# Reciprocal square roots as one GpSimd power in a delta-rule attention and FFN kernel

## Chip, cores and metric

The kernel runs on the 8 cores of one Trainium2 chip; each core takes two of the 16 sequences and no core talks to another. The metric is the device time of the slowest core, in microseconds. VectorE, ScalarE, GpSimd, TensorE and SyncE (DMA issue only) of a core work side by side and wait for each other by semaphores.

## The reference, cut to what matters

```python
x = hidden                                        # (16, 512, 128)
xn = x * rsqrt(mean(x*x) + 1e-6) * ln1
q = l2norm(silu(xn @ Wq)); k = l2norm(silu(xn @ Wk))   # per head of 8: x * rsqrt(sum(x*x) + 1e-6)
v = silu(xn @ Wv); beta = sigmoid(xn @ Wb)
for t in range(512):                              # 16 heads, state S of 8 x 8
    S += beta_t * k_t (v_t - S k_t)^T;  o_t = S q_t
h = x + o @ Wo
h = h + (silu(y @ Wg) * (y @ Wu)) @ Wd            # y = h * rsqrt(mean(h*h) + 1e-6) * ln2
z = layernorm(x + h)                              # (z - mean) / sqrt(var + 1e-5)
out = layernorm(z + fp8(z) @ W8^T + bias)         # fp8(z): z rounded to e4m3
```

## The kernel before

A core cuts its 512 steps into 8 tiles of 64 steps x 2 sequences (128 rows) and these into six segments of 1, 1, 2, 2, 1, 1 tiles (`SEG_TILES`). A tile has 8 chunks of 8 steps, so the segments have 8, 8, 16, 16, 8, 8 of the 64 chunks.

**Before the scan.** For each segment ScalarE squares x with an accumulated row sum (L574, into `ssx`), VectorE makes the root `rsx` of it (`norm_x`, one call for segments 0 and 1, one for 2 to 5), ScalarE scales x (L565), TensorE transposes and projects it (L383, L395), ScalarE applies silu and tanh. DMAs move q, k, v and beta to 128 lanes (`raw`), with few steps per lane: 16 per lane in the segments of one tile, 32 in those of two (`lane_tokens`). ScalarE squares q and k there (L622), and VectorE's `norm_qk` sums the squares (L924, two reductions), makes the roots `rs` of q and k together (32 or 64 columns), and multiplies k's root by beta (L928, `rsb`). The rows are then scaled by the roots (`make_rows`, L264), the products of all pairs of steps in a chunk are made (L277) and summed, and a triangular solve (L288, L291) turns a chunk's rows into ones the scan can use. VectorE does this for segment 0 (`first_products`, `first_solve`), with `norm_qk(1)` running beside it; GpSimd does it for segments 1 to 5 (`pairs`, `solve_rows`).

**The scan.** VectorE runs the 64 chunks in order, five dependent instructions each: product with the state (L989, `ws`), reduction (L994, `nu`), copy (L996), product (L1000, `dn`), scan (L1005, `states`). After the first product, the copy, the second product and the scan it calls `next(beside, None)`: one step of the background.

**The background** is a generator over `plan`, a hand-written list of (chunk from which on, stage, segment). At most two stages of different segments run at once; each round gives each running stage one step, which is one VectorE instruction with, if need be, a wait in front. Behind the scan (chunk 64) a second stage joins only if its entry is marked BESIDE. VectorE takes its instructions in program order, so a wait of one stage holds up the other. Stages: NORM_QK (`norm_qk`), READ_0 and READ_1 (read-outs of segments 0 and 1), NORM_H (`norm_h`, the root before the FFN), GATED_0/1 (gate times up), NORM_1 and NORM_2 (`layernorm` with which = 0 and 1: statistics L1060, aggregation L1064, root, shift L1073), QUANTISE (the fp8 rounding). Read-outs of the other segments are GpSimd's (`read_outs`), in an order written out at the end of its program, between `pairs` and `solve_rows` of later segments.

**The root** is `rsqrt`: eight VectorE instructions (L839 to L858), seven of them dependent on one before: scale and epsilon, a guess by integer arithmetic on the bits, and a polynomial polish.

ScalarE and TensorE follow the segments in a fixed order too: read-out selection (L435), attention output (L440, L447), y (L565), its transposition (L383), gate and up (L471), silu (L678), down (L482), first norm (L567, `w1`), the fp8 linear (L502), second norm (`yout`) and its store. For the last segment VectorE applies both norms itself (L1049, L1053).

Of the kernel before, what the change touches and what calls it, by code (L numbers as in the profile page):

```python
# [20 lines left out]
P = 128  # L21
# [20 lines left out]
D = 128  # L42
H = 16
# [22 lines left out]
DONE, BESIDE = object(), object()  # L66

# [41 lines left out]
def build():  # L109
# [20 lines left out]
    with ctx:  # L130
# [19 lines left out]
        def of_segs(name, size):  # L150
# [41 lines left out]

        banks = [psum(f"bank{i}") for i in range(8)]
# [23 lines left out]
                                                                      "yout_ok"))  # L217
        stored = [sem(f"stored{i}") for i in range(2)]
# [338 lines left out]
        def _(sc):  # L557
# [13 lines left out]
            def square_x(s):  # L571
                sc.wait_ge(x_in[s], 16)
                for m in range(TILE0[s], TILE0[s] + SEG_TILES[s]):
                    last = activation(x_squares[:, m, :], xa[:, m, :], ACT.Square, accum_out=ssx[:, m:m + 1])  # L574
                last.then_inc(ssx_ok, 1)
# [41 lines left out]
            def squares(s):  # L617
                n = lane_tokens(s)
                raw_arrived(sc, s)
                if s >= 2:  # L620
                    sc.wait_ge(norm_ok[s - 2], 1)
# [37 lines left out]
            def squares_of_h(s):  # L659
# [3 lines left out]
                for j in range(n):  # L663
                    last = activation(h_squares[b][:, j, :], hh[:, j, :], ACT.Square, accum_out=ssh[b][:, j:j + 1])
# [102 lines left out]
        def _(pool):  # L767
            tt = nc.gpsimd.tensor_tensor
            did, after = counter(pool, pool_done)

            def pairs(s):
                prod, nc_ = pprod[1], lane_chunks(s)
                pool.wait_ge(norm_ok[s], 1)
# [33 lines left out]

            for s in range(2):
                pool.wait_ge(qkvb_ok, 4 * (s + 1))
                to_pair_lanes(nc.gpsimd, s, BY_SP, TQ * NB, raw_by_pool[s])  # L810
            pairs(1)
# [14 lines left out]
            read_outs(LAST, 0, TQ - 1)  # L826

        @block.vector
        def _(dve):
# [78 lines left out]
            x_temps, qk_temps = temps("x", NT), [temps(f"qk{i}", 2 * max_lane) for i in range(2)]  # L908
            h_temps, ln_temps = ([temps(f"{name}{i}", MAX_M) for i in range(n)] for name, n in (("h", 2), ("ln", 4)))

            def norm_x(first, last):
                dve.wait_ge(ssx_ok, last)
                m = slice(TILE0[first], TILE0[last - 1] + SEG_TILES[last - 1])
                yield from rsqrt(rsx[:, m], ssx[:, m], m.stop - m.start, 1.0 / D, RMS_EPS, x_temps, rsx_ok)

            def norm_qk(s):
# [3 lines left out]
                if s >= 2:  # L920
                    dve.wait_ge(rows_ok[s - 2], 1)
# [278 lines left out]
```

## Time and profile before

| | us |
|---|---|
| median of 3 runs (lowest, highest) | 239.93 (238.69, 240.32) |
| profiled execution, span of its slowest core | 239.2 |
| spans of the 8 cores | 236.5 to 239.2 |
| VectorE busy, 721 instructions | 193.2 (81%) |
| GpSimd busy, 220 instructions | 117.8 (49%) |
| TensorE matmuls busy | 100.0 (42%) |
| ScalarE busy | 48.1 (20%) |

The profile is one execution, on its slowest core; its span goes from the first instruction to the last, and the median of the runs lies 0.7 us above it. The last instruction is the store of the last segment, issued at 237.27 us.

Times in the rows are microseconds from the start of the span. In a row of the timeline stand: start, duration, engine (PE is TensorE, DVE is VectorE, ACT is ScalarE, POOL is GpSimd), line, operation, tile written <- tiles read, their shapes (partitions x elements), how many instructions are merged, and in brackets the engine's idle time before it and what ended it. In a row of a stretch stand: the stretch, its length, and for each engine its busy time with the number of its instructions in brackets; then the granted TensorE clock, the share of DMA and GB/s. A "sum" row adds up stretches that are asked for together.

### The profile page before, as it was taken

To read this page: it belongs to the slowest core of one execution; us is meant where nothing else is said; L and a number is where in the kernel's file an instruction comes from. 1 tells how busy PE (TensorE), PEld (TensorE's weight loads), DVE (VectorE), ACT (ScalarE), POOL (GpSimd) and SP (SyncE) were. 2 spreads that over 40 slices of the span, in tenths; PEclk is the share of its full clock that TensorE was granted. 3 is DMA by queue.
4 is the path that set the end of the run, shared out by engine and by line. 5 is a ranking of instruction groups with operands and counts; after the bars stand their busy time and mean duration, and the time that the engine had idled before them with its cause. 6 is when DMAs were issued, how large, how long until landed. Compare 5 with 4: busy or idle time off the path is not lost.

```text
span 239.2 us, 3267 instructions; the slowest of 8 cores (236.5 to 239.2 us)
## 1 busy us (share of the span) xinstructions
PE 100.0 (42%) x428; PEld 82.6 (35%) x428; DVE 193.2 (81%) x721; ACT 48.1 (20%) x162; POOL 117.8 (49%) x220
## 2 busy tenths in 40 slices
PE   0166626752000500942263052055375881487720
PEld 0154517742000400832153052043363671276610
DVE  1343994999999999999989999889879999955663
ACT  3444250242000101200220012021014111313410
POOL 0041387298859883045878577865335446400000
PEclk9999795555555555575555557558955597558985
DMA  4922112331018400830000500060000000000000
GB/s 79 322 73 59 55 55 69 59 98 33 0 23 183 115 11 20 184 82 0 4 0 8 136 14 0 7 138 0 0 12 0 0 4 22 1 0 0 23 14 12
DMA packets 14182, 11.45 MB, mean 48 GB/s; under 512 B 7536, under 2 KB 12656, under 8 KB 14160
## 3 DMA queue, kind: packets, MB, share of 16 engines
q1 hardware_dynamic: 12960, 10.24, 17.8%
q10 hardware_dynamic: 1008, 0.80, 1.1%
q0 software_dynamic: 192, 0.20, 0.3%
q14 instruction: 18, 0.15, 0.2%
q8 instruction: 4, 0.07, 0.1%
HBM read 2.64 MB, written 0.52 MB: 13 GB/s over the span
## 4 chain that ended last, share of the span: by engine, by line
DVE 46%; issue 32%; PE 10%; DMA 4%; ACT 3%; DVEq 2%; SPq 1%; ACTq 0%
DVE states L1005 9%; DVE ws L989 5%; DVE nu L994 5%; DVE dn L1000 5%; DVE dn L996 3%; DMA xa<-x 3%; PE bank L482 2%; PE bank L435 2%; PE bank L471 1%; DVE own_qs L303 1%; PE bank L440 1%; DMA raw<-qkvb 1%; DVE osum L1025 1%; DVE act L1040 1%; SPq L334 1%
## 5 line engine op out<-in xcount | busy, mean ns | idle before, releaser
L1005 DVE TENSOR_TENSOR_SCAN states<-cs,dn 128x144 f32<-128x144 f32 x64 | 36.7, 574 | 3.9 <-issue 0.8
L303 POOL TENSOR_TENSOR qs<-states,kwq 128x256 f32<-128x256 f32 (+1 forms) x30 | 19.7, 676 | 35.8 <-DVE states L1005 35.8
L989 DVE TENSOR_TENSOR ws<-kwq,states 128x128 f32<-128x128 f32 x63 | 29.8, 473 | 4.4 <-DVE ws L957 1.1
L288 POOL TENSOR_TENSOR solve_tmp<-pair,rows 128x192 f32<-128x192 f32 (+10 forms) x35 | 20.9, 598 | 5.7 <-POOL pair L787 1.0
L291 POOL TENSOR_TENSOR rows<-rows,solve_tmp 128x192 f32<-128x192 f32 (+10 forms) x35 | 21.0, 599 | 5.0
L435 PE MATMUL bank<-osum,cs 128*128 128x64 f32 (+1 forms) x48 | 10.5, 394 | 25.3 <-DVE osum L1025 25.3
L1000 DVE TENSOR_TENSOR dn<-nu,kwq 128x128 f32<-128x128 f32 x64 | 20.6, 322 | 0.1
L994 DVE TENSOR_REDUCE nu<-ws 128x16 f32<-128x144 f32 x64 | 18.8, 294 | 1.5
L435 PEld LDWEIGHTS bank<-osum,cs 128*128 128x128 f32 x48 | 10.0, 308 | 25.8 <-issue 25.8
L482 PE MATMUL bank<-w2s,act 128*128 128x128 f32 x64 | 11.6, 334 | 14.8 <-DVE act L1040 14.8
L803 POOL TENSOR_TENSOR qs<-qs 128x128 f32<-128x128 f32 (+2 forms) x30 | 15.5, 517 | 4.3
L395 PE MATMUL bank<-xT,wqkvb 128*128 128x128 f32 (+1 forms) x48 | 15.4, 502 | 4.0 <-ACT xT L588 4.0
L471 PE MATMUL bank<-yT,wg 128*128 128x128 f32 (+1 forms) x48 | 14.5, 449 | 3.7 <-ACT yT L673 3.7
L996 DVE COPY dn<-states 128x16 f32<-128x16 f32 x63 | 16.0, 253 | 0.1
L482 PEld LDWEIGHTS bank<-w2s,act 128*128 128x128 f32 x64 | 10.3, 236 | 15.8 <-issue 15.7
L277 POOL TENSOR_TENSOR pprod<-rows 128x96 f32<-128x96 f32 (+10 forms) x35 | 14.4, 443 | 0.0
L395 PEld LDWEIGHTS bank<-xT,wqkvb 128*128 128x128 f32 x48 | 11.9, 323 | 6.7 <-issue 5.7
L471 PE MATMUL bank<-yT,wu 128*128 128x128 f32 (+1 forms) x48 | 13.3, 421 | 0.0
L471 PEld LDWEIGHTS bank<-yT,wg 128*128 128x128 f32 x48 | 11.2, 292 | 5.9 <-issue 5.1
L264 POOL TENSOR_TENSOR rows<-raw,rsb 128x128 f32<-128x128 f32 (+1 forms) x5 | 3.1, 619 | 19.3 <-DVE rsb L928 19.0
L383 PE MATMUL bank<-w1s,y 128*128 128x128 f32 x8 | 2.9, 420 | 22.8 <-ACT y L565 22.8
L440 PE MATMUL bank<-xa,w1s 128*128 128x128 f32 (+1 forms) x24 | 8.4, 443 | 8.8 <-ACT oT L657 7.8
(127 smaller groups left out, 269.3 us busy)
## 6 DMA issues: line engine op xcount, KB each, us to landing
kwq<-rows SPq DMA_DIRECT2D x8, 384.0 KB, 6.1
kwq<-rows SPq DMA_DIRECT2D x12, 192.0 KB, 3.6
raw<-qkvb SPq DMA_DIRECT2D x16, 64.0 KB, 2.4
w2s<-pack SPq DMA_DIRECT2D x1, 961.5 KB, 9.6
cs<-consts SPq DMA_DIRECT2D x1, 841.5 KB, 7.2
raw<-qkvb SPq DMA_DIRECT2D x26, 32.0 KB, 2.0
w1s<-pack ACTq DMA_DIRECT2D x1, 264.5 KB, 3.1
xa<-x SPq DMA_DIRECT2D x4, 64.0 KB, 4.4
```

The lines of the kernel that those rows point to most:

```text
L288: k = did(tt(t, coef, r[:, :, :, j:j + 1].broadcast_to(shape), ALU.mult))
L291: added = tt(r[:, :, :, j + 1:], r[:, :, :, j + 1:], t, ALU.add)
L303: return tt(dst[:, :, v].rearrange("p k (c i) -> p c k i", i=C), st, qq, ALU.mult)
L395: last = mm(bank[:, i * w:(i + 1) * w], wqkvb[:, which, :], cols(xT[s % 2], s), start=True, stop=True)
L435: last = mm(dst, select[:, b, v, :], osum_of(s)[:, v].rearrange("p (m t) -> p m t", t=TT), start=(v == 0), stop=(v == V2 - 1))
L471: last = mm(bank[:, i * w:(i + 1) * w], weights[:, c * P:(c + 1) * P], cols(yT, s), start=True, stop=True)
L482: last = mm(ps_z[:, j * P:(j + 1) * P], act[:, half, at:at + P], wd[:, c, :], start=False, stop=(j == n - 1 and c == FC - 1))
L989: tt(w[:, :, :, 0:DK], rows_w.rearrange("p k i -> p i k").unsqueeze(2).broadcast_to(shape), before.rearrange("p (v k) -> p v k", v=V2).uns ...
L994: V.tensor_reduce(nu[:], w, AX_X, ALU.add).then_inc(scan_ok, 1)
L996: V.tensor_copy(d[:, :, 0], before).then_inc(scan_ok, 1)
L1000: tt(d[:].rearrange("p (v k) i -> p v k i", v=V2)[:, :, :, 1:], nu[:].rearrange("p i v -> p v i").unsqueeze(2).broadcast_to(shape), rows_k ...
L1005: V.tensor_tensor_scan(states[s % 2][:, n].rearrange("p g i -> p (g i)"), keep, d[:].rearrange("p g i -> p (g i)"), 0.0, ALU.mult, ALU.add ...
```

## The change

The root becomes two GpSimd instructions, an addition of epsilon and one `tensor_tensor` with the operator `pow` and a column of -0.5. The factor 1/D moves into ScalarE's squares (`scale=ROOT_MEAN`). It replaces `rsqrt` for x (both calls), for q and k of all six segments (with the product by beta, which moves to GpSimd as well), for the h of the last segment, and for the LayerNorms (3, 1), (4, 0), (5, 0), (4, 1), (5, 1) of (segment, which). The roots of h of segments 0 to 4 and the other seven LayerNorms stay on VectorE. GpSimd takes the roots of x ahead of its raw transfers, that of q and k at the head of `pairs(s)`, and the late ones after all of its read-outs. In a late LayerNorm VectorE waits for GpSimd right behind the aggregation. NORM_H of segment 5 leaves the plan.

```diff
+LATE_ROOTS = ((3, 1), (4, 0), (5, 0), (4, 1), (5, 1))
...
-                    last = activation(x_squares[:, m, :], xa[:, m, :], ACT.Square, accum_out=ssx[:, m:m + 1])
+                    last = activation(x_squares[:, m, :], xa[:, m, :], ACT.Square, scale=ROOT_MEAN, accum_out=ssx[:, m:m + 1])
...
+            def root(dst, src, n, eps):
+                after(did(nc.gpsimd.tensor_scalar(src, src, eps, None, ALU.add)))
+                return tt(dst, src, minus_half[:, 0:1].broadcast_to([P, n]), ALU.pow)
+
+            def root_x(first, last):
+                pool.wait_ge(ssx_ok, last)
+                m = slice(TILE0[first], TILE0[last - 1] + SEG_TILES[last - 1])
+                root(rsx[:, m], ssx[:, m], m.stop - m.start, RMS_EPS).then_inc(rsx_ok, 1)
+
+            def root_qk(s):
+                i, n = s % 2, lane_tokens(s)
+                pool.wait_ge(norm_ok[s], 2)
+                if s >= 2:
+                    pool.wait_ge(rows_ok[s - 2], 1)
+                root(rs[i][:, 0:2 * n], ss[i][:, 0:2 * n], 2 * n, RMS_EPS).then_inc(root_ok[s], 1)
+                raw_arrived(pool, s)
+                pool.wait_ge(root_ok[s], 1)
+                tt(rsb[i][:, 0:n], rs[i][:, n:2 * n], raw_of(s)[:, 0, 3, :], ALU.mult).then_inc(root_ok[s], 1)
+
+            def late_root(s, which):
+                b, n = s % 2, SEG_TILES[s]
+                pool.wait_ge(aggr_ok, LATE_ROOTS.index((s, which)) + 1)
+                root(rsl[b][:, which, 0:n], mv[b][:, which, 0:n, 1], n, LN_EPS).then_inc(rsl_ok, 1)
+
             def pairs(s):
                 prod, nc_ = pprod[1], lane_chunks(s)
-                pool.wait_ge(norm_ok[s], 1)
+                root_qk(s)
+                pool.wait_ge(root_ok[s], 2)
...
+            root_x(0, 2)
+            root_x(2, NSEG)
             for s in range(2):
                 pool.wait_ge(qkvb_ok, 4 * (s + 1))
                 to_pair_lanes(nc.gpsimd, s, BY_SP, TQ * NB, raw_by_pool[s])
+            root_qk(0)
             pairs(1)
...
             read_outs(LAST, 0, TQ - 1)
+            pool.wait_ge(ssh_ok, NSEG)
+            root(rsh[LAST % 2][:, 0:1], ssh[LAST % 2][:, 0:1], 1, RMS_EPS).then_inc(rsh_ok, 1)
+            for s, which in LATE_ROOTS:
+                late_root(s, which)
...
                 for w in (1, 0):
-                    k = did(V.tensor_reduce(ss[i][:, w * n:(w + 1) * n], squares[:, w], AX_X, ALU.add))
-                    yield
-                after(k)
-                yield from rsqrt(rs[i][:, 0:2 * n], ss[i][:, 0:2 * n], 2 * n, 1.0, RMS_EPS, qk_temps[i])
-                tt(rsb[i][:, 0:n], rs[i][:, n:2 * n], raw_of(s)[:, 0, 3, :], ALU.mult).then_inc(norm_ok[s], 1)
-                yield
+                    V.tensor_reduce(ss[i][:, w * n:(w + 1) * n], squares[:, w], AX_X, ALU.add).then_inc(norm_ok[s], 1)
+                    yield
...
-                dve.wait_ge(norm_ok[0], 1)
+                dve.wait_ge(root_ok[0], 2)
...
-                after(k)
-                yield from rsqrt(rsl[b][:, which, 0:n], mv[b][:, which, 0:n, 1], n, 1.0, LN_EPS,
-                                 ln_temps[2 * b + which])
+                    aggregated = V.bn_aggr(mv[b][:, which, j, :], stats[b][:, which, j, :])
+                    if j < n - 1 or (s, which) not in LATE_ROOTS:
+                        k = did(aggregated)
+                    else:
+                        aggregated.then_inc(aggr_ok, 1)
+                    yield
+                if (s, which) in LATE_ROOTS:
+                    dve.wait_ge(rsl_ok, LATE_ROOTS.index((s, which)) + 1)
+                else:
+                    after(k)
+                    yield from rsqrt(rsl[b][:, which, 0:n], mv[b][:, which, 0:n, 1], n, 1.0, LN_EPS,
+                                     ln_temps[2 * b + which])
...
-            alone(norm_x(0, 2))
-            dve.wait_ge(rsx_ok, 1)
-            alone(norm_x(2, NSEG))
...
-                    (62, NORM_H, 4), (64, QUANTISE, 3, BESIDE), (64, GATED_0, 4), (64, NORM_H, 5),
+                    (62, NORM_H, 4), (64, QUANTISE, 3, BESIDE), (64, GATED_0, 4),
```

## Rows read from the trace of the kernel before

**Rows 1.** Busy time (and instructions) of each engine before, in, after the scan

```profile
0.00:41.00 41.00, 18.26 (x62) 14.34 (x62) 21.65 (x93) 15.71 (x57) 14.35 (x35) 0.91 0.38 103
...
41.00:209.00 168.00, 66.06 (x274) 54.72 (x273) 155.34 (x543) 26.01 (x85) 103.40 (x185) 0.58 0.18 41
...
209.00:239.20 30.20, 15.73 (x96) 13.56 (x94) 16.24 (x88) 6.43 (x21) 0.00 (x0) 0.73 0.03 10
```

**Rows 2.** Timeline of the start: VectorE's first root of x, ScalarE's scaling

```profile
5.37 0.17 DVE L839 TENSOR_SCALAR x_x<-ssx 128x2 f32<-128x2 f32 x1 [0.50 <-ACT x_squares L574]
...
9.91 0.68 ACT L565 ACTIVATE xn<-xa,rsx 128x128 f32<-128x128 f32 x2
```

**Rows 3.** Timeline of the start: roots and row products of segments 0 and 1

```profile
21.14 0.65 DVE L924 TENSOR_REDUCE ss<-sq 128x16 f32<-128x128 f32 x2 [3.93 <-ACT sq L622]
...
21.89 0.18 DVE L839 TENSOR_SCALAR qk_x<-ss 128x32 f32<-128x32 f32 x1
...
23.59 0.41 ACT L622 ACTIVATE sq<-raw 128x256 f32<-128x256 f32 x1
...
24.23 0.29 DVE L264 TENSOR_TENSOR rows<-raw,rsb 128x128 f32<-128x128 f32 x1
...
25.49 0.28 DVE L277 TENSOR_TENSOR pprod<-rows 128x112 f32<-128x112 f32 x1
...
27.58 0.97 DVE L945 TENSOR_REDUCE pair<-pprod 128x28 f32<-128x224 f32 x2
```

**Rows 4.** Sum over seven chunks with small background operations; a chunk with none

```profile
sum 13.02, PE 7.18 PEld 5.56 DVE 12.60 ACT 3.79 POOL 1.15; mean PE 1.03 PEld 0.79 DVE 1.80 ACT 0.54 POOL 0.16
...
159.59:161.48 1.89, 1.89 (x6) 1.44 (x6) 1.57 (x5) 0.60 (x1) 0.49 (x2) 0.50 0.57 180
```

**Rows 5.** Sum over the twelve chunks with nothing beside them

```profile
sum 28.04, PE 12.69 PEld 9.99 DVE 24.24 ACT 3.92 POOL 23.21; mean PE 1.06 PEld 0.83 DVE 2.02 ACT 0.33 POOL 1.93
```

**Rows 6.** Timeline: GpSimd's instruction and the scan step beside it; one without

```profile
79.50 1.04 POOL L288 TENSOR_TENSOR solve_tmp<-pair,rows 128x448 f32<-128x448 f32 x1 [0.20 <-POOL pair L787]
...
79.57 1.28 DVE L1005 TENSOR_TENSOR_SCAN states<-cs,dn 128x144 f32<-128x144 f32 x1
...
204.27 0.46 DVE L1005 TENSOR_TENSOR_SCAN states<-cs,dn 128x144 f32<-128x144 f32 x1
```

**Rows 7.** Timeline: GpSimd's products on 128 and 448 columns

```profile
27.79 0.45 POOL L264 TENSOR_TENSOR rows<-raw,rsb 128x128 f32<-128x128 f32 x1 [8.95 <-DVE rsb L928]
...
55.73 1.04 POOL L288 TENSOR_TENSOR solve_tmp<-pair,rows 128x448 f32<-128x448 f32 x1 [0.20 <-POOL pair L787]
```

**Rows 8.** Timeline: last read-out sum of segment 2 and TensorE's use of it

```profile
134.81 0.37 POOL L806 TENSOR_TENSOR osum<-qs 128x64 f32<-128x64 f32 x1
...
140.54 1.92 PE L435 MATMUL bank<-osum,cs 128*128 128x128 f32 x8
```

**Rows 9.** Timeline of the end

```profile
215.95 0.15 DVE L839 TENSOR_SCALAR h_x<-ssh 128x1 f32<-128x1 f32 x1 [0.89 <-ACT h_squares L664]
...
218.76 1.06 PE L482 MATMUL bank<-w2s,act 128*128 128x128 f32 x8
...
219.81 0.37 ACT L565 ACTIVATE y<-bank,rsh 128x128 f32<-128x128 f32 x1 [2.03 <-DVE rsh L858]
...
221.65 0.16 DVE L1073 SCALAR_TENSOR_TENSOR shift<-mv,rsl 128x2 f32<-128x2 f32 x1
...
221.96 0.81 ACT L567 ACTIVATE yout<-bank,shift,rsl 128x128 f32<-128x128 f32 x2 [0.96 <-DVE shift L1073]
...
227.77 0.37 DVE L1064 BATCH_NORM_AGGREGATE mv<-stats 128x2 f32<-128x6 f32 x2
...
230.31 0.41 DVE L1049 TENSOR_SCALAR w<-bank,mv,rsl 128x128 f32<-128x128 f32 x1
...
234.59 0.18 DVE L1064 BATCH_NORM_AGGREGATE mv<-stats 128x2 f32<-128x6 f32 x1
...
236.78 0.41 DVE L1053 TENSOR_SCALAR yout<-bank,mv,rsl 128x128 f32<-128x128 f32 x1 [0.18 <-DVE rsl L858]
```

More of the change, by code:

```diff
@@ L42 @@
 D = 128
+ROOT_MEAN = D ** -0.5
 H = 16
@@ L190, in build @@
         yout = two("yout", [P, MAX_M, D])
+        minus_half = sb("minus_half", [P, 1])
         banks = [psum(f"bank{i}") for i in range(8)]
@@ L217, in build @@
                                                                       "yout_ok"))
+        root_ok, aggr_ok, rsl_ok = per_seg("root_ok"), sem("aggr_ok"), sem("rsl_ok")
         stored = [sem(f"stored{i}") for i in range(2)]
@@ L620, in squares @@
                 if s >= 2:
-                    sc.wait_ge(norm_ok[s - 2], 1)
+                    sc.wait_ge(norm_ok[s - 2], 2)
                 activation(sq[s % 2][:, 0:DK * 2 * n].rearrange("p (d w t) -> p d w t", d=DK, w=2),
@@ L663, in squares_of_h @@
                 for j in range(n):
-                    last = activation(h_squares[b][:, j, :], hh[:, j, :], ACT.Square, accum_out=ssh[b][:, j:j + 1])
+                    last = activation(h_squares[b][:, j, :], hh[:, j, :], ACT.Square, scale=ROOT_MEAN, accum_out=ssh[b][:, j:j + 1])
                 last.then_inc(ssh_ok, 1)
@@ L806, in read_outs @@
                     tt(osum_of(s)[:, :, at], part[:, 0], part[:, 1], ALU.add).then_inc(osum_ok[s], 1)
+            after(did(nc.gpsimd.memset(minus_half[:], -0.5)))
+            root_x(0, 2)
+            root_x(2, NSEG)
             for s in range(2):
@@ L906, in temps @@
                 return [sb(f"{name}_{part}", [P, n]) for part in ("x0", "t", "w")]
-            x_temps, qk_temps = temps("x", NT), [temps(f"qk{i}", 2 * max_lane) for i in range(2)]
             h_temps, ln_temps = ([temps(f"{name}{i}", MAX_M) for i in range(n)] for name, n in (("h", 2), ("ln", 4)))
[L911 to L914, printed above, removed]
             def norm_qk(s):
@@ L920, in norm_qk @@
                 if s >= 2:
-                    dve.wait_ge(rows_ok[s - 2], 1)
+                    dve.wait_ge(root_ok[s - 2], 1)
                 squares = sq[i][:, 0:DK * 2 * n].rearrange("p (d w t) -> p w t d", d=DK, w=2)
                 for w in (1, 0):
-                    k = did(V.tensor_reduce(ss[i][:, w * n:(w + 1) * n], squares[:, w], AX_X, ALU.add))
+                    V.tensor_reduce(ss[i][:, w * n:(w + 1) * n], squares[:, w], AX_X, ALU.add).then_inc(norm_ok[s], 1)
                     yield
-                after(k)
-                yield from rsqrt(rs[i][:, 0:2 * n], ss[i][:, 0:2 * n], 2 * n, 1.0, RMS_EPS, qk_temps[i])
-                tt(rsb[i][:, 0:n], rs[i][:, n:2 * n], raw_of(s)[:, 0, 3, :], ALU.mult).then_inc(norm_ok[s], 1)
-                yield
             def first_products():
                 prod = pprod[0]
-                dve.wait_ge(norm_ok[0], 1)
+                dve.wait_ge(root_ok[0], 2)
                 for k in make_rows(tt, did, 0):
@@ L1031, in norm_h @@
                 n = SEG_TILES[s]
-                yield from rsqrt(rsh[s % 2][:, 0:n], ssh[s % 2][:, 0:n], n, 1.0 / D, RMS_EPS, h_temps[s % 2], rsh_ok)
+                yield from rsqrt(rsh[s % 2][:, 0:n], ssh[s % 2][:, 0:n], n, 1.0, RMS_EPS, h_temps[s % 2], rsh_ok)
             def gated(s, half):
@@ L1063, in layernorm @@
                 for j in range(n):
-                    k = did(V.bn_aggr(mv[b][:, which, j, :], stats[b][:, which, j, :]))
-                    yield
-                after(k)
-                yield from rsqrt(rsl[b][:, which, 0:n], mv[b][:, which, 0:n, 1], n, 1.0, LN_EPS,
-                                 ln_temps[2 * b + which])
+                    aggregated = V.bn_aggr(mv[b][:, which, j, :], stats[b][:, which, j, :])
[3 more added lines that the diff above has]
+                        aggregated.then_inc(aggr_ok, 1)
+                    yield
+                if (s, which) in LATE_ROOTS:
[4 more added lines that the diff above has]
+                                     ln_temps[2 * b + which])
                 if s == LAST:
```

## The prediction

> **What bounds the kernel now.** I read the stretches of time first, then VectorE's own order of work, then who waits for whom. Between 41 and 209 us VectorE is busy 155.3 of 168.0 us [rows 1]: that is the scan, 64 chunks of five instructions, with background work put into its gaps. GpSimd is busy 103.4 us of the same stretch, TensorE 66.1, ScalarE 26.0: none of them has to be faster. Before 41 us and after 209 us VectorE is busy about half of the time (21.7 of 41.0, 16.2 of 30.2 us), so there the latency of a chain counts, from instruction to instruction across engines. A step taken off VectorE is therefore worth three different things in three places: its latency in the start, its slot in the scan, its latency in the end.
>
> **The start, x.** The root of the first two x tiles can begin at 5.37 us on VectorE, but the scaling that needs it starts at 9.91, because ScalarE first squares all tiles, the last of which waits for its load [rows 2]. On GpSimd the chain is signal 0.14, add 0.28, signal 0.13, power, signal 0.1: about 0.65 us plus the power from 5.27. It is hidden as long as the power on two columns takes under 3.9 us. The six later columns are wanted at 16.6 us and ready at 10. I cost both at nothing; the cover is ScalarE's row of squares and the x load. Queued behind these two on GpSimd stand only its six raw transfers, which wait for ScalarE until 14.9 us.
>
> **The start, q and k.** Segment 0 is a pure chain. VectorE's reductions end at 21.79, eight operations of 0.15 to 0.2 us and the beta product follow, and the first row product starts at 24.23: 2.44 us [rows 3]. The signals in these sums are read from neighbouring rows of the timeline, 0.10 to 0.14 us each. On GpSimd: 0.14 + add 0.30 + 0.13 + power of 32 columns + 0.13 + product 0.28 + 0.14 = 1.12 us plus the power. At 0.3 us for the power the row product could start at 23.2. But right behind it VectorE takes the first reduction of segment 1, whose squares ScalarE delivers at 24.00 [rows 3]: only 0.34 us of the 1.0 survive. Then comes the second part: the nine background operations of segment 1 no longer lie between the seven pair products, which take 25.49 to 27.58 now and would take 1.1 us alone (0.20 to 0.11 us from start to start). Together the pair reduction moves from 27.58 to about 26.4, and the scan start with it, since from there to 40.6 the chain is VectorE's solve: -1.2 us. GpSimd's pairs of segment 1 move ahead by as much, so what the two engines do to each other stays as it is.
>
> **The scan.** Segments 2 to 5 lose nine VectorE operations each, 36 in all. What is a slot worth? Seven chunks with four to five small operations beside them and hardly any GpSimd take 13.02 / 7 = 1.86 us; the barest chunk I find, with nothing beside it and GpSimd at 0.49 us, takes 1.89 [rows 4]. So small operations run in the 0.1 us that each scan step waits for the one before, and cost nothing. Only where GpSimd works too do they queue. The bounds for the 36 are 0 and their whole durations, 36 x 0.18 = 6.5 us (0.18 is the first of the eight, [rows 3]); nearest are the seven chunks, so I take 1.0. Fewer operations cannot make the scan longer by themselves.
>
> Against it stands what GpSimd does to VectorE. Twelve chunks with nothing beside them, but GpSimd busy 23.21 us in all, take 28.04 us, 5.7 more than 12 x 1.86: 0.25 us of VectorE for each us of GpSimd [rows 5]. A single pair shows how: the scan step takes 1.28 us beside a GpSimd instruction of 1.04 us that began 0.07 us ahead, and 0.46 us elsewhere [rows 6]; it began to work when GpSimd's had ended. The twelve new instructions of the scan (add 0.3 to 0.35, product 0.28 to 0.35, power at least as long) are 3.9 us at the price of a plain product, so +1.0 us. At that price the scan gains nothing, and start and end are the whole gain. A quarter is a mean over many GpSimd instructions of 0.3 to 1.0 us; the pair shows that one long instruction can cost VectorE nearly its whole length, as the chain of the scan cannot go on without its next two-input operation. That is the bound on the other side, and the second rival.
>
> The Trainium skill ("SBUF — State Buffer", section "SBUF: two separate sides") says that GpSimd and VectorE share one port pair as an exclusive lock for the whole instruction, which an operation with two SBUF inputs needs. The trace agrees (1.28 against 0.46 us). Taken by itself it gives the time of the second rival, and a quarter of the price gives the first.
>
> **The price of the power.** No row shows one. On GpSimd a two-input product takes 0.45 us at 128 columns and 1.04 at 448 [rows 7]: 1.8 ns a column over 0.21 us, so 0.27 at 32 columns. Lower bound: a power is one such pass, 1.8 ns a column. Upper bound, an estimate: it is a logarithm, a product and an exponential, some 20 passes, 36 ns a column: 2.5 us on 64 columns, 1.4 on 32, 0.3 on one or two. VectorE's eight passes, which only polish a guess, would be 15 ns. The nearest row is the same instruction with another operator, so I take the lower part, 6 ns a column (0.6 us at 64, 0.4 at 32), and keep both ends. Where columns count: the four scan segments hold 64 + 64 + 32 + 32 = 192; if VectorE is locked for 0.85 of each, that is 163; the start adds up to 45, the end 5. One ns more per column costs some 0.21 us of the kernel.
>
> Every other GpSimd queue position holds: read-outs of segment 2 now wait behind the root of segment 4 by 1.2 us and the power, but TensorE takes their result at 140.54, 5.4 us after the last sum is done [rows 8]. In the view of waits no scan step of the segments from 1 on waits for a transfer of its keys, so GpSimd's pairs may shift by some us.
>
> **The end.** GpSimd has no work at all in this stretch [rows 1]. (a) The last h: its chain starts at 215.95 on VectorE and is cut by two waits, so y starts at 219.81 [rows 9]. On GpSimd it is ready before ScalarE is free at 217.8, but TensorE takes y's transposition behind the down products that end at 219.8, so 0.45 us is left of 2.0. (b) LayerNorm (3, 1): with the h root gone from the plan, LayerNorm (4, 0) starts a round earlier, and its statistics wait for those down products between the two aggregations of (3, 1). The aggregation moves from 219.37 to about 220.2; add, power and signals then take 1.0, and the shift comes at 221.25 instead of 221.65. ScalarE's yout and behind it the gates of the last segment follow: -0.4. (c) LayerNorms (5, 0) and (4, 1): the aggregation ends at 227.95, w starts at 230.31, 2.36 us. On GpSimd 0.14 + 0.25 + 0.13 + power 0.27 + 0.12 = 0.92: -1.4. The second root follows at once, so the quantisation behind the shift keeps its distance, since it waits for ScalarE's xr anyway. (d) LayerNorm (5, 1): 234.77 to 236.78, 2.01 us, against 0.92: -1.1. Sum of the end: -2.9, of which each 0.1 us on the price of a tiny power takes 0.4.
>
> **Sum.** Start -1.2, scan 0.0 (-1.0 + 1.0), end -2.9 = -4.1 at the lowest price; 6 ns instead of 1.8 costs 4.2 x 0.21 = 0.9. That is -3.2 on a span of 239.2; the median of the runs is 239.93, 0.7 above the span, so about 236.8.
>
> **Rivals.** (1) The power is cheap, as forecast: 235.8 to 238.0. For it: the same instruction form on the same engine. Chance 0.53. (2) The power is dear, 36 ns a column, and VectorE stands still behind it. For it: the lock of [rows 6]. Then the start is -1.2 + 1.5, the scan 0.85 x 192 x 34 ns = +5.5, the end -2.6: +3.2, 243.1; at 60 ns 248. It is slower than now from about 21 ns a column, by 1% from 33. The same rows speak for it whenever an instruction on GpSimd is long. Chance 0.23. (3) The gains go as fast as they come: 15 to 25 ns, or the end's blocking waits cost more than (b) to (d) allow (VectorE now stands still where it used to interleave two LayerNorms), or the first power has a cost of its own that outlasts 9.91 us. At 15 ns it is -1.3, 238.6; at 25 ns +0.8, 240.7. Chance 0.24. (4) The change doesn't do what it says, since VectorE waits for GpSimd as long as it worked before: that needs GpSimd busy when a root is due. It stands idle before its raw transfers and through all of the end, so I give this nothing beyond case 3.
>
> The Trainium skill ("GPSIMD Engine Reference", section "4.1 Engine selection") speaks against the change as such: elementwise work belongs on VectorE, GpSimd being about twice as slow with two inputs. Here a 128-column product takes 0.45 us on GpSimd against 0.29, so the trace agrees; the change replaces eight by two, and the rule would only win through the price of rival 2.
>
> **Chances and range.** 1% is about what a measurement of this kernel can tell from no change. Case 1 lies mostly under 237.5; I give faster 0.53, within 1% 0.24, slower 0.23. The range goes from 234.6 (the lower bound, and the 36 slots worth 1 us more) up to 244.0, just over case 2 at 36 ns; prices far beyond that are the part left out.
>
> **What the profile after would show.** The power on 2, 6, 32 and 64 columns: its duration decides between the cases, and whether its slope is 2 or 36 ns a column. Row products of segment 0 at or under 24.0; pair reduction near 26.4; scan start near 39.4. Chunks 1, 2, 8 and 9 hardly shorter with nothing beside them. A scan step or ws of over 1 us beside each power of 64 columns if it is dear. In the end 0.9 us from aggregation to w and to yout. Wrong would be: a root of x later than 9.9 us; a gap of VectorE before (3, 1)'s shift longer than now; a slot of the scan worth 0.1 us after all.

## The result, and the profile after

The changed kernel takes 250.61 us (median of 4 runs, 250.24 to 251.68) against 239.54 us (238.69 to 240.32) for the kernel before, run beside it: a ratio of 1.047, 95% interval 1.043 to 1.052. It is slower by 11 us. The forecast was 236.8 us with a range up to 244.0; the time lies outside, on the other side. The profiled execution has a span of 248.7 us.

The page of the profile shows it in two lines. The first row is from its summary of the chain that ended last (shares of the span), the second from its list of the costliest groups. GpSimd stands at the head of the one, where before it did not appear at all, and its six powers at the head of the other.

```profile
POOL 36%; issue 18%; DVE 16%; PE 15%; DMA 5%; ACT 4%; SPq 3%; POOLq 1%; DVEq 1%; ACTq 0%
...
L777 POOL TENSOR_TENSOR rs<-ss,minus_half 128x32 f32<-128x32 f32 (+1 forms) x6 | 43.2, 7193 | 0.9
```

The stretches start, scan and end of the kernel after, as in [rows 1] (busy time and instructions of TensorE's matmuls, its weight loads, VectorE, ScalarE, GpSimd). The scan is 14 us longer and VectorE is not busier in it (154.59 against 155.34); GpSimd is, by 41 us.

```profile
0.00:38.00 38.00, 18.47 (x65) 14.78 (x65) 13.08 (x60) 16.05 (x57) 23.11 (x32) 0.91 0.38 102
38.00:220.00 182.00, 69.78 (x271) 57.22 (x270) 154.59 (x505) 25.85 (x85) 144.25 (x212) 0.54 0.18 40
220.00:248.70 28.70, 15.44 (x96) 13.12 (x94) 10.74 (x40) 6.63 (x21) 4.92 (x12) 0.74 0.04 10
```

The powers of the kernel after by shape, least, median and most ns. A power of 64 columns takes 10.70 us, one of 32 takes 5.44, of six 1.36, of two 0.72, of one 0.57: some 160 ns a column over 0.4 us. The upper bound of the forecast was 36 ns a column.

```profile
L777 POOL TENSOR_TENSOR rs<-ss,minus_half x6: 5444/5510/10696, 19.7 to 151.4; 128x32 f32<-128x32 f32 x4, 128x64 f32<-128x64 f32 x2
L777 POOL TENSOR_TENSOR rsl<-mv,minus_half x5: 567/578/719, 232.0 to 245.6; 128x1 f32<-128x1 f32 x4, 128x2 f32<-128x2 f32 x1
L777 POOL TENSOR_TENSOR rsx<-ssx,minus_half x2: 717/1038/1359, 5.6 to 8.7; 128x2 f32<-128x2 f32 x1, 128x6 f32<-128x6 f32 x1
L777 POOL TENSOR_TENSOR rsh<-ssh,minus_half x1: 579/579/579, 227.6 to 227.6; 128x1 f32<-128x1 f32 x1
```

Does VectorE stand still meanwhile, as rival 2 has it? These are two chunks of the scan with nothing beside them, and GpSimd in its power of 64 columns (48.58 to 59.28 us): 1.86 us each, which is the length of an undisturbed chunk [rows 4]. The scan does not feel the power here.

```profile
55.85:57.71 1.86, 0.00 (x0) 0.00 (x0) 1.53 (x6) 0.42 (x1) 1.86 (x1) 0.50 0.01 3
57.71:59.57 1.86, 0.00 (x0) 0.00 (x0) 1.53 (x6) 0.00 (x0) 1.72 (x2) 0.50 0.00 0
```

The time went into three waits. The first is at the change from segment 1 to 2. The timeline of the kernel after, GpSimd, SyncE and VectorE: GpSimd ends the solve of segment 2 at 81.56 us (68.16 in the kernel before), SyncE can send the u tiles and the keys only then, and VectorE stands for 4.55 and then 4.22 us on this core, the slowest (2.81 and 3.66 on core 0). Before, the same transfers were issued at 68.23 and 71.19, and nothing waited for them.

```profile
81.14 0.42 POOL L295 TENSOR_TENSOR rows<-rows,solve_tmp 128x64 f32<-128x64 f32 x1
...
81.63 2.56 SPq L358 DMA_DIRECT2D u<-rows  x4
84.62 5.78 SPq L362 DMA_DIRECT2D kwq<-rows  x4
...
85.59 0.40 DVE L984 COPY ws<-u 128x256 f32<-128x256 f32 x1 [4.55 <-DMA u<-rows]
90.21 0.39 DVE L1016 TENSOR_TENSOR ws<-kwq,states 128x128 f32<-128x128 f32 x1 [4.22 <-DMA kwq<-rows]
```

The second is in chunk 40, where VectorE's plan has the root of h of segment 2. The last read-out sum of segment 2 ends on GpSimd at 150.90 us (135.18 before), and TensorE waits 9.16 us for it. VectorE then waits 1.04 us for ScalarE's squares on this core and on two others, and 3.74 or 3.75 us on the other five; the last row is of core 0.

```profile
150.58 0.32 POOL L835 TENSOR_TENSOR osum<-qs 128x64 f32<-128x64 f32 x1
...
151.25 2.05 PE L439 MATMUL bank<-osum,cs 128*128 128x128 f32 x8 [9.16 <-POOL osum L835]
...
156.85 0.17 DVE L876 TENSOR_SCALAR h_x<-ssh 128x2 f32<-128x2 f32 x1 [1.04 <-ACT h_squares L668]
```

```profile
156.03 0.21 DVE L876 TENSOR_SCALAR h_x<-ssh 128x2 f32<-128x2 f32 x1 [3.74 <-ACT h_squares L668]
```

The third is in chunk 51. The last read-out sum of segment 3 ends on GpSimd at 186.57 us (174.70 before), TensorE waits 5.67 us for it, and VectorE, whose plan has the root of h of segment 3 at that chunk, 4.41 us for ScalarE's squares behind it:

```profile
186.24 0.33 POOL L835 TENSOR_TENSOR osum<-qs 128x64 f32<-128x64 f32 x1
...
186.93 2.05 PE L439 MATMUL bank<-osum,cs 128*128 128x128 f32 x8 [5.67 <-POOL osum L835]
...
192.53 0.17 DVE L876 TENSOR_SCALAR h_x<-ssh 128x2 f32<-128x2 f32 x1 [4.41 <-ACT h_squares L668]
```

The timeline of the start (the power of x's first two columns and ScalarE's scaling, against [rows 2]; the power of segment 0 and VectorE's first row product, against [rows 3]) and of the end (against [rows 9]). The scaling starts at 8.08 us and waits for no power; the row product waits 6.54 us. In the end the wait from aggregation to w is now 1.0 us behind the second aggregation instead of 2.2, that to the last yout 1.28 instead of 2.0.

```profile
5.62 0.72 POOL L777 TENSOR_TENSOR rsx<-ssx,minus_half 128x2 f32<-128x2 f32 x1
...
8.08 0.68 ACT L569 ACTIVATE xn<-xa,rsx 128x128 f32<-128x128 f32 x2
...
19.66 5.45 POOL L777 TENSOR_TENSOR rs<-ss,minus_half 128x32 f32<-128x32 f32 x1
...
25.57 0.29 DVE L268 TENSOR_TENSOR rows<-raw,rsb 128x128 f32<-128x128 f32 x1 [6.54 <-POOL rsb L792]
...
238.97 0.37 DVE L1091 BATCH_NORM_AGGREGATE mv<-stats 128x2 f32<-128x6 f32 x2
240.35 0.41 DVE L1076 TENSOR_SCALAR w<-bank,mv,rsl 128x128 f32<-128x128 f32 x1 [1.02 <-POOL rsl L777]
...
244.84 0.18 DVE L1091 BATCH_NORM_AGGREGATE mv<-stats 128x2 f32<-128x6 f32 x1
246.30 0.41 DVE L1080 TENSOR_SCALAR yout<-bank,mv,rsl 128x128 f32<-128x128 f32 x1 [1.28 <-POOL rsl L777]
```

### The profile page after: what moved, and what is told of

The parts are those of the page before. It is cut to its first block, busy times and chain, and to the rows that moved or that the text cites. A ratio compares the mean times of both kernels' runs of the same rounds, so it can differ in the third digit from the quotient of the medians.

```text
span 248.7 us, 3126 instructions; the slowest of 8 cores (247.1 to 248.7 us)
## 1 busy us (share of the span) xinstructions
PE 103.7 (42%) x428; PEld 85.1 (34%) x428; DVE 178.4 (72%) x603; ACT 48.5 (20%) x162; POOL 172.3 (69%) x255
## 4 chain that ended last, share of the span: by engine, by line
POOL 36%; issue 18%; DVE 16%; PE 15%; DMA 5%; ACT 4%; SPq 3%; POOLq 1%; DVEq 1%; ACTq 0%
POOL rs L777 11%; PE bank L475 5%; POOL rows L295 5%; POOL solve_tmp L292 5%; POOL pprod L281 3%; DVE states L1032 3%; POOL qs L307 3%; POOL qs L832 3%; PE bank L439 2%; DMA kwq<-rows 2%; PE bank L444 2%; DVE nu L1021 2%; DMA xa<-x 2%; POOL pprod L816 2%; DVE dn L1027 2%
## 5 line engine op out<-in xcount | busy, mean ns | idle before, releaser
L777 POOL TENSOR_TENSOR rs<-ss,minus_half 128x32 f32<-128x32 f32 (+1 forms) x6 | 43.2, 7193 | 0.9
L1032 DVE TENSOR_TENSOR_SCAN states<-cs,dn 128x144 f32<-128x144 f32 x64 | 36.1, 564 | 3.6
L307 POOL TENSOR_TENSOR qs<-states,kwq 128x256 f32<-128x256 f32 (+1 forms) x30 | 19.1, 656 | 13.6 <-DVE states L1032 13.6
L295 POOL TENSOR_TENSOR rows<-rows,solve_tmp 128x192 f32<-128x192 f32 (+10 forms) x35 | 21.5, 613 | 5.3 <-POOL solve_tmp L292 0.4
L1027 DVE TENSOR_TENSOR dn<-nu,kwq 128x128 f32<-128x128 f32 x64 | 22.5, 352 | 0.2
L486 PE MATMUL bank<-w2s,act 128*128 128x128 f32 x64 | 12.7, 357 | 15.5 <-DVE act L1067 15.5
L832 POOL TENSOR_TENSOR qs<-qs 128x128 f32<-128x128 f32 (+2 forms) x30 | 15.7, 524 | 4.3
L486 PEld LDWEIGHTS bank<-w2s,act 128*128 128x128 f32 x64 | 11.5, 260 | 16.8 <-issue 16.6
L1023 DVE COPY dn<-states 128x16 f32<-128x16 f32 x63 | 17.1, 271 | 0.1
L475 PE MATMUL bank<-yT,wu 128*128 128x128 f32 (+1 forms) x48 | 13.4, 424 | 0.0
L444 PE MATMUL bank<-xa,w1s 128*128 128x128 f32 (+1 forms) x24 | 9.4, 490 | 9.6 <-ACT oT L661 7.8
```

Of the source, the lines that this page charges most:

```text
L295: added = tt(r[:, :, :, j + 1:], r[:, :, :, j + 1:], t, ALU.add)
L307: return tt(dst[:, :, v].rearrange("p k (c i) -> p c k i", i=C), st, qq, ALU.mult)
L475: last = mm(bank[:, i * w:(i + 1) * w], weights[:, c * P:(c + 1) * P], cols(yT, s), start=True, stop=True)
L486: last = mm(ps_z[:, j * P:(j + 1) * P], act[:, half, at:at + P], wd[:, c, :], start=False, stop=(j == n - 1 and c == FC - 1))
L777: return tt(dst, src, minus_half[:, 0:1].broadcast_to([P, n]), ALU.pow)
L1027: tt(d[:].rearrange("p (v k) i -> p v k i", v=V2)[:, :, :, 1:], nu[:].rearrange("p i v -> p v i").unsqueeze(2).broadcast_to(shape), rows_k ...
```

## The experiments

For each kernel, three distances between fixed instructions of VectorE, as medians of the eight cores: A, from the first reduction of segment 0 to the start of the scan; B, from there to the last read-out product of the scan; C, from there to the last yout. The cores lie about 0.5 us to either side, in a few rows up to 1.5 (B of the kernel after: 180.7 to 183.5). The times of the first two rows are those of the section above. Each ratio is to runs of the kernel before made beside that kernel, whose medians from the third row on are 239.29 to 239.43 us.

| kernel | time, us (range) | ratio to before (95%) | A | B | C |
|---|---|---|---|---|---|
| before | 239.54 (238.69-240.32) | | 19.5 | 168.4 | 27.5 |
| after | 250.61 (250.24-251.68) | 1.047 (1.043-1.052) | 19.1 | 182.2 | 25.6 |
| product_all | 234.86 (234.66-235.24) | 0.982 (0.978-0.985) | 18.2 | 167.6 | 25.7 |
| product_23 | 238.26 (237.23-238.84) | 0.996 (0.994-0.998) | 19.0 | 170.1 | 25.4 |
| qk_only | 252.94 (252.32-253.67) | 1.058 (1.053-1.063) | 18.6 | 183.3 | 27.0 |
| late_only | 237.41 (236.70-237.90) | 0.992 (0.989-0.995) | 19.5 | 167.7 | 25.1 |
| qk_back | 239.45 (238.43-239.94) | 1.000 (0.998-1.002) | 20.2 | 169.6 | 25.3 |
| idle_power | 239.60 (239.19-240.13) | 1.001 (1.000-1.003) | 19.8 | 168.3 | 27.4 |
| idle_products | 243.67 (243.13-244.62) | 1.020 (1.016-1.023) | 19.6 | 172.6 | 27.5 |
| late_4 | 238.82 (238.11-239.43) | 0.999 (0.997-1.000) | 19.7 | 169.4 | 25.8 |
| late_45 | 240.24 (239.77-241.11) | 1.003 (1.001-1.006) | 19.4 | 171.2 | 25.7 |
| late_45_n53 | 241.40 (240.70-241.82) | 1.009 (1.007-1.012) | 19.6 | 171.1 | 25.8 |
| late_n53 | 240.81 (240.02-241.96) | 1.006 (1.004-1.009) | 19.6 | 170.7 | 25.7 |
| x_tiles_kept | 239.39 (238.48-239.82) | 1.000 (0.999-1.002) | 20.1 | 169.6 | 25.1 |
| x_both | 239.13 (238.02-239.68) | 0.998 (0.996-1.001) | 19.5 | 169.0 | 25.7 |
| late_pad46 | 237.51 (236.86-238.08) | 0.993 (0.990-0.995) | 19.9 | 167.9 | 25.8 |
| pool_pad4 | 238.44 (237.63-239.25) | 0.997 (0.996-0.999) | 19.7 | 168.6 | 25.9 |

**1. What the change would be with a cheap power: product_all.** The six long powers become products, all queues and waits stay. The roots of q and k are thus left out and the results are not the reference's; the kernel is there for its time alone. The edit in short:

```diff
-root(rs, ss, 2 * n, RMS_EPS)          # add, then tensor_tensor pow
+root(rs, ss, 2 * n, RMS_EPS, mult)    # add, then tensor_tensor mult by a 0.001 column
```

> The changed kernel with the six powers of q and k replaced by plain products with 0.001 on the same tiles (so q, k and all that follows have other values; the waits and the instruction count are the same). Theory A (the length of the powers, standing in GpSimd's queue, is the whole loss): 4 x 5.2 + 2 x 10.2 = 41 us less on GpSimd, and the time falls from 250.6 to 236 to 237, the sum forecast for a cheap power. Theory B (the two more waits across engines in each root, and what moved with them, cost time by themselves): it stays above 239.5. Theory C (VectorE is locked while a power runs): also 236 to 237, so it is not told apart here.

Measured 234.86 us. The product of 32 columns takes 0.24 us where the power takes 5.45. Against the kernel before, A is 1.3 us shorter (forecast 1.2), B 0.8 (forecast 0), C 1.8 (forecast 2.9), -4.5 in the times (forecast -4.1 at the lowest price). So the whole of the difference to the kernel after, 15.7 us, goes with the duration of six instructions, and the waits that the change adds do not cost it its gain.

**2. Which part does it: qk_only, late_only, qk_back.** The diffs are those of the change, applied in part: qk_only moves the roots of q and k alone, late_only the last h and the five LayerNorms alone, qk_back everything but q and k.

> The kernel before with only the roots of q and k on GpSimd (x, last h and LayerNorms on VectorE). Theory A: all of the loss and none of the gain in the end: 252 to 253. Theory B (the loss lies in the end or at x): under 245.

> The kernel before with only the last h and the five late LayerNorms on GpSimd; the roots of x and of q and k on VectorE. Theory A: 237.5 to 238.5, the same as with x on GpSimd, since the root of x is hidden behind ScalarE's squares and the load. If the root of x on GpSimd is worth something, this one is slower than qk_back by more than 0.5 us.

> The changed kernel with the roots of q and k back on VectorE; those of x, of the last h and of the five late LayerNorms stay GpSimd's powers. Theory A: GpSimd is idle where these are due, only the end changes; the profile after shows 28.3 us from the end of the scan to the end of the span against 30.1 before, so 237.5 to 238.5. Theory B: 239.5 or more.

Moving q and k alone costs 13.6 us, moving the end alone gains 1.9: late_only is faster than both kernels. qk_back was to equal it and came 2.0 us slower; that is taken up in part 6.

**3. Does a power hold VectorE: idle_power, idle_products.** GpSimd sits idle for 9 us ahead of the read-outs of segment 2. In that place (in short):

```diff
+tt(idle_out[:, 0:48], idle_in[:, 0:48], half broadcast to 48, pow)         # idle_power
 read_outs(2, 0, 2)
---
+7 x tt(idle_out[448 columns], idle_in[448 columns], half broadcast, mult)  # idle_products
 read_outs(2, 0, 2)
```

> The kernel before with one power of 48 scratch columns added on GpSimd, at a place of its queue where it sat idle for some 9 us (ahead of the first read-outs of segment 2), so that nothing waits for it; its result is used by nobody. By the powers of the changed kernel it runs 0.4 + 48 x 0.162 = 8.2 us. Theory A (the loss is only the length of the powers in GpSimd's own queue, VectorE goes on beside them): 0 to +0.5 us against before. Theory C (a power holds VectorE off for as long as it runs, as GpSimd products do in part): VectorE is the bound there, so +6 to +8 us.

> The kernel before with seven chained products of 448 scratch columns on GpSimd at the same place, about 8.2 us by their 1.04 to 1.2 us each: the same time of GpSimd as the run with the power, but spent on moving operands. The forecast's own price (0.25 us of VectorE per us of GpSimd products) gives +2 us; at 0.4 it gives +3.3. If a power disturbs VectorE as much as products do, this run and the one with the power come out equal; if it is only GpSimd's arithmetic, without operands to move, this one is slower by 2 us or more.

The timeline of the run with the power: GpSimd's instruction and three of VectorE's beside it, at their usual lengths. Its 48 inputs all hold 1.5, and its 8.18 us fit the line through the powers of the changed kernel.

```profile
92.02 8.18 POOL L820 TENSOR_TENSOR idle_out<-idle_in,half 128x48 f32<-128x48 f32 x1
...
92.62 0.39 DVE L993 TENSOR_TENSOR ws<-kwq,states 128x128 f32<-128x128 f32 x1 [0.24 <-DVE ws L961]
...
93.34 0.17 DVE L1000 COPY dn<-states 128x16 f32<-128x16 f32 x1
...
93.92 0.46 DVE L1009 TENSOR_TENSOR_SCAN states<-cs,dn 128x144 f32<-128x144 f32 x1
```

The run with the products, the same instructions of VectorE:

```profile
91.73 7.56 POOL L821 TENSOR_TENSOR idle_out<-idle_in,half 128x448 f32<-128x448 f32 x7
...
92.33 0.70 DVE L994 TENSOR_TENSOR ws<-kwq,states 128x128 f32<-128x128 f32 x1 [0.24 <-DVE ws L962]
92.95 0.93 DVE L856 SCALAR_TENSOR_TENSOR h_w<-h_t 128x1 f32<-128x1 f32 x1
...
94.08 0.89 DVE L1001 COPY dn<-states 128x16 f32<-128x16 f32 x1
```

And the chunk that begins there, first with the power, then with the products: 1.86 us against 4.18. The next one is 2.43 against 4.18.

```profile
92.62:94.48 1.86, 0.00 (x0) 0.02 (x1) 1.72 (x9) 0.37 (x1) 1.86 (x1) 0.50 0.16 35
```

```profile
92.33:96.51 4.18, 0.00 (x0) 0.00 (x0) 4.08 (x9) 0.37 (x1) 3.61 (x5) 0.50 0.35 56
```

8.2 us of power cost nothing clear of the spread (239.60 against 239.36, ratio interval 1.000 to 1.003); 7.6 us of products cost 4.3 us (243.67 - 239.36), 0.57 us of time for each us of products. The forecast charged a power as it would a product, and a product at less than half of what these cost.

**4. Which powers: product_23.** As product_all, but in segments 2 and 3 alone (64 columns each).

> The changed kernel with the powers of q and k of segments 2 and 3 alone replaced by products with 0.001 (their roots are not computed; the other four powers stay): 21.2 of the 43.2 us of powers are gone. Theory A in the form of a queue with due times: the powers of segment 0 and 1 still cost the start some 3.5 us over the 234.9 of the run without any, the others are hidden: 238 to 240. If instead each us of power costs the same wherever it stands (15.7 us for 43.2, 0.36 per us): 250.6 - 7.7 = 242.9.

Measured 238.26 us, inside the 238 to 240 expected. The two powers of segments 2 and 3, half of the time of all six, make 12.35 of the 15.75 us. So the price is not the same for each us of power. My reason for the rest was wrong, though: the start is only 0.8 us longer than without a power (A), B 2.5. The power of segment 1 runs beside VectorE's first solve, which in the kernel after then goes undisturbed and takes back 3 us of what the power of segment 0 cost.

**5. Is it the due time: late_45, late_4, late_45_n53, late_n53.** In late_only, segments 4 and 5 (or 4 alone) take q's and k's root on GpSimd. In short, without the counterpart in VectorE's `norm_qk`:

```diff
 def pairs(s):
-    pool.wait_ge(norm_ok[s], 1)
+    if s >= 4: root_qk(s)                                              # late_4: s == 4
+    pool.wait_ge(*((root_ok[s], 2) if s >= 4 else (norm_ok[s], 1)))    # late_4: s == 4
--- plan of VectorE, the two kernels _n53
-(51, NORM_H, 3), (53, QUANTISE, 2), (56, GATED_0, 3), (56, GATED_1, 3)
+(53, NORM_H, 3), (53, QUANTISE, 2), (57, GATED_0, 3), (57, GATED_1, 3)
```

> The kernel with last h and late LayerNorms on GpSimd (237.41) in which the roots of q and k of segments 4 and 5 alone go to GpSimd too (two powers of 32 columns, 5.4 us each). Theory A with due times: GpSimd has time there (it sat idle 3.3 us ahead of the products of segment 5, and the rows of segments 4 and 5 are needed late), VectorE loses some 18 instructions of 0.10 us beside the scan, less what the later stretch of GpSimd costs: 236.5 to 237.4. If each us of power costs 0.36 us wherever it stands (15.7 us for 43.2): 241.3.

> The kernel with last h and late LayerNorms on GpSimd (237.41), with the root of q and k of segment 4 alone also on GpSimd. In the run with segments 4 and 5 (240.24) the scan was ahead of 237.41's by 3.6 us at chunk 49 and then lost 4.1 us at chunk 51, where VectorE waited for h of segment 3, whose read-outs had come late because GpSimd took the power of segment 5 ahead of them. Theory A (only what GpSimd owes at a due time costs): with segment 4's power alone the read-outs of segment 3 are late by nothing, 235.5 to 237. Rival (a power costs wherever it stands): 238.8, half way to 240.24.

> The run with the powers of segments 4 and 5 (240.24) with one entry of VectorE's plan moved: the root of h of segment 3 begins beside chunk 53 instead of 51, and the gate products of segment 3 beside chunk 57 instead of 56. Theory A: VectorE no longer stands before an operand that GpSimd owes it, the 4.3 us before that root go, and what is late is only the work behind it: 236 to 237.5. Rival (the wait turns up again in the feed-forward stages or at the end): 239.5 to 240.5.

> The control of the last: the same two moves of the plan in the kernel with no power of q and k on GpSimd (237.41), where VectorE waited only 0.4 us for that root. Theory A: 237.0 to 238.0, no gain, so that a gain of the other run is the power's wait gone and not a better plan. If the plan itself was bad there: 236 or less.

late_45 was to gain and lost 2.8 us; late_4 lost 1.4. In late_45 the wait in chunk 51 is back (the rows of this part are of core 0):

```profile
181.31 0.17 DVE L874 TENSOR_SCALAR h_x<-ssh 128x2 f32<-128x2 f32 x1 [4.29 <-ACT h_squares L668]
```

Until then its scan was 2.7 us ahead (from its start to chunk 49). late_4 has no such wait and still gives its lead back. Its chunks 24 to 31 and then 32 to 45:

```profile
106.47:125.49 19.02, 6.71 (x29) 5.79 (x30) 17.40 (x67) 2.94 (x9) 16.50 (x24) 0.50 0.00 1
...
125.49:164.09 38.60, 13.57 (x44) 10.37 (x43) 36.56 (x118) 4.70 (x14) 32.31 (x63) 0.57 0.21 47
```

The same chunks of late_only:

```profile
107.42:128.89 21.47, 6.98 (x30) 6.05 (x31) 19.82 (x68) 2.94 (x9) 17.84 (x36) 0.50 0.02 3
...
128.89:164.11 35.22, 12.06 (x43) 9.28 (x42) 32.46 (x118) 4.80 (x14) 25.06 (x49) 0.60 0.22 50
```

While GpSimd takes the power (5.65 us of its 16.50) it moves few operands, and VectorE gains 2.45 us. The products that it owes then come 7 us later (32.31 busy against 25.06), and VectorE loses 3.38 us beside them, more than it had gained. So the power of late_4 costs by the work it pushes back. That this is the rule for every place is not shown: late_45 has the same power in the same place, its chunks 32 to 45 take 34.04 us, and it gains until chunk 49. The only place where a power was seen to cost nothing is one where GpSimd would be idle anyway, as in idle_power.

Moving the plan did not help: the wait of chunk 51 went (chunk 51 takes 2.09 instead of 6.50 us), but VectorE then waits for the gate products of segment 3 and for w of segment 2 (0.58 and 0.81 us on core 0), and chunks 53 and 57 take 3.85 and 4.15 us instead of 2.16 and 2.27. The control shows that most of that is the plan's: late_n53 is 3.4 us slower than late_only. With that plan the two powers cost only 0.6 us (241.40 - 240.81, with ranges that overlap) instead of 2.8, so about 2 us of their price hung on that due time; a plan that keeps both was not found.

**6. Two microseconds that no wait explains: x_tiles_kept, x_both, late_pad46, pool_pad4.** qk_back differs from late_only only in that GpSimd takes the roots of x. Its x tiles are scaled no later (10.3 to 10.4 us before the first reduction of segment 0, against 10.3 to 11.3), and it is slower by 0.7 us in A and 1.9 in B.

```diff
+x_temps = temps("x", NT)                                   # x_tiles_kept: qk_back, allocated, unused
+alone(norm_x(...)) twice, on zeros, result to a scratch    # x_both: qk_back, VectorE's 18 instructions back
+46 x V.memset(pad[:, i:i + 1], 0.0)                        # late_pad46: late_only, VectorE, at the start
+2 x (tensor_scalar add, tensor_tensor pow) on scratch      # pool_pad4: late_only, GpSimd, at the start
```

> The kernel with only x, last h and late LayerNorms on GpSimd (239.45) with the three temporaries of x's root allocated as before though nobody uses them, so that the tiles behind them lie where they lay in the kernel with x's root on VectorE (237.41). If the 2.0 us between those two is where tiles lie in SBUF: 237.4. If it is the root of x on GpSimd itself (a later or earlier start, another order): 239.4.

> The kernel with x, last h and late LayerNorms on GpSimd (239.45), to whose VectorE the 18 instructions of two more rsqrts of the same shapes are added where it waits for the projections (their results go to a tile nobody reads). Theory P (the 2.0 us between that kernel and the one with x's root left on VectorE come from where the later instructions stand in VectorE's program: its trace has short stalls at fixed instruction numbers, 360 and 492 in the one, 89, 418 and 483 in the other, and they fall in other chunks): 237.4. Theory G (they come from GpSimd taking the roots of x): 239.4.

> The kernel with last h and late LayerNorms alone on GpSimd (237.41), with 46 single-column fills of a scratch tile added to VectorE where it waits for the projections. The stalls at fixed instruction numbers stand some 65 instructions or a multiple apart; 18 fewer instructions (as without x's root) and 46 more would then put the later instructions at the same place between two of them. Theory P: 239.4 as the kernel without x's root on VectorE, if the spacing is 64. Theory G, or fills that nothing waits for: 237.4. Anything else, 238 to 241, says that the place matters but not with that spacing.

> The kernel with last h and late LayerNorms alone on GpSimd (237.41), to whose GpSimd four instructions are added at the start (two sums of 0.00001 and two powers, of 2 and 6 columns of scratch), while VectorE keeps the roots of x. Theory G1 (four more instructions at the start of GpSimd's program move its later ones against VectorE's, and that costs the 2 us of the kernel with x's roots on GpSimd): 239.4. Theory G2 (it is what hangs on x's root itself): 237.4.

Where the tiles lie is not it (239.39). With VectorE's 18 instructions back, x_both gets the 0.7 us of A back (0.33 of it was a stall in the first products of qk_back); how they do it is not shown. Most of B stays (169.0), and 46 more instructions in late_only change nothing (237.51). Four added instructions on GpSimd cost 1.0 us of the time and 0.9 of B's 1.9, though VectorE's program is that of late_only. The rest stays open. From chunk to chunk the lengths of late_only and qk_back are equal to within 0.02 us over long stretches, and then part by 0.1 to 0.9 us for a few chunks in which GpSimd's products run at another phase to VectorE's (chunks 34 to 37: 10.0 us against 11.8); the two cores that I compared part in the same chunks.

## Why the prediction was wrong

**The price of the power** is the term of the sum that failed. It was bounded by 1.8 and 36 ns a column, the upper one an estimate of twenty passes, and taken at 6; the powers show some 160 ns a column over 0.4 us. The nearest row by the name of the instruction was not near by cost: the same form with another operator takes 0.24 us at 32 columns, and this one 5.45. The bound from above had no row behind it, and should have been left open or argued as a queue: at which duration does GpSimd become late?

**What a dear power does** was wrong too. Rival 2 priced it as VectorE standing still; at 160 ns it would give 239.9 + 0.21 x 160 - 4, about 270 us. Measured are 250.6, since VectorE is not held: [rows 6] show a product's case, but a chunk beside a power takes 1.86 us and ws in idle_power 0.39. The Trainium skill ("SBUF — State Buffer", section "SBUF: two separate sides") has the shared port pair locked for the whole of an instruction. The products of idle_products agree with it (a copy of 0.17 us takes 0.89), the power does not, though it too reads and writes SBUF; the measurement decides.

**"Every other GpSimd queue position holds"** was the second step that failed, and it hid the real mechanism. That GpSimd's pairs may shift "by some us" was true for some us. The slack of segment 2's keys was in the trace of the kernel before, though not among the rows read: sent from 71.19 to 76.8 us, and wanted at the start of chunk 16, some 90 us or later. The powers of segments 0, 1 and 2 (5.45, 5.45 and 10.70 us) stand ahead of that solve and used the slack up: it ended 13.4 us later. For the read-outs of segment 2 the prediction did look at a slack, 5.4 us [rows 8], and counted only the root of segment 4 against it; with five powers ahead of the last of them it came 15.7 us later. The last one of segment 3 came 11.9 us later.

The three waits are nearly the whole loss. As medians of the eight cores, chunks 15, 40 and 51 take 8.91, 5.60 and 6.90 us, against 3.06, 2.06 and 2.12 in product_all: added up core by core, 14.1 of the 14.6 us by which B is longer. (On the slowest core chunk 15 alone takes 11.62.) The other chunks are shorter and longer in turn and nearly cancel; chunks 3 to 8 are 7.2 us shorter together. product_23 bears it out: without the powers of segments 2 and 3 the three chunks take 4.34, 2.45 and 4.42 us. None of the four rivals is this mechanism. Rival 4 came nearest, but it asked whether GpSimd is busy when a root is due, not what stands behind the root.

**The start of x** held: the power of two columns takes 0.72 us, the scaling starts at 8.08 us, hidden. The 0.7 us by which A is longer in qk_back than in late_only (part 6) were in no term.

**The start of q and k**: -1.2 forecast, -1.3 in product_all, the kernel for which that price holds. With the real power it is -0.4: the pair reduction comes 3 us later, and VectorE's solve, whose neighbour on GpSimd is then a power and not products, is 3.3 us shorter.

**The scan**: 36 operations less, 12 more on GpSimd, forecast 0.0; product_all 0.8 us shorter, of which late_only, without them, already has 0.7. The price of 0.25 us per us of GpSimd was a mean over mixed work; the large products of idle_products, one behind the other, cost 0.57.

**The end**: forecast -2.9, measured -1.8 to -2.3 (C). The powers of one column take 0.57 us instead of 0.27, which by the forecast's own 0.4 per 0.1 us is 1.2 us less; the roots (c) and (d) gave 1.2 and 0.7 instead of 1.4 and 1.1. Nothing is left over for a cost of the blocking waits of (b). The range's lower end, 234.6, is 0.2 us under what its own terms give (239.9 - 4.1 - 1.0).

**The Trainium skill's rule** ("GPSIMD Engine Reference", section "4.1 Engine selection") that elementwise work belongs on VectorE pointed the right way, but its factor of about two is not the size seen here: eight VectorE operations on 32 columns take 1.4 us, the one power 5.4. The prediction let that rule win only through the price of rival 2; it won through the length of the powers in GpSimd's queue.

## What to carry to other kernels

An operator that no row shows may have no neighbour among the same engine's products: here it took over 20 times as long. Ask from which duration it would make a queue late, and give the cases beyond that a real chance. Before work is put into another engine's queue, write down for each later result of that queue when it is ready and when it is first wanted; the smallest slack bounds what can be added, and a busy share of 49% says nothing about it. Such an instruction pays where there are few columns: on one column the power replaces eight dependent operations and saved 0.7 to 1.2 us of latency at the end of the kernel after, and late_only, which moves little else, is the faster for it (237.41 us, ratio 0.992, interval 0.989 to 0.995, the best of the kernels here that compute everything).

## What the runs showed of the hardware

- A power on GpSimd takes about 160 ns a column over 0.4 us (0.57 us at 1, 0.72 at 2, 1.36 at 6, 5.45 at 32, 8.18 at 48, 10.70 at 64 columns); a product of 32 columns takes 0.24 us.
- Eight microseconds of it beside VectorE's scan left the time within 0.3 us (239.60 against 239.36). 7.6 us of products of 448 columns cost 4.3 us, and single instructions of VectorE of 0.15 to 0.17 us, a copy among them, then take up to 0.93 us.
- Four instructions more at the start of GpSimd's program, with nobody waiting for them, made late_only slower by 1.0 us (238.44 against 237.41; ratios to before 0.997, interval 0.996 to 0.999, against 0.992, 0.989 to 0.995).
